# Two attentions, layer one and experts of different groups in one turn

### What is the reference?

```python
x = x + single_head_cross_attention(layernorm(x), ctx)   # 120 keys
p = relu(layernorm(x).mean(tokens) @ Wg1 + bg1) @ Wg2 + bg2
w = softmax(top2(p))                        # 4 experts, per batch
h = layernorm(x)
q, k, v = (h @ sum_e(w[e] * W[e]) + w @ b)  # mixed weights
x = x + softmax(q k' / sqrt(8)) v @ Wo + bo              # 16 heads
x = x + cross_attention(layernorm(x), ctx, mask)         # 16 heads
h = layernorm(x)
g = softmax(top2(h @ router))               # 8 experts, per token
x = x + sum_e(g[e] * (gelu(h @ w1[e] + b1[e]) @ w2[e] + b2[e]))
```

### What was edited?

A turn now holds work of three groups. `ORDER` gives 24 slots: the eight cross attention units of group t - 1 (`d_`), the eight self attention units of group t (`c`), and between them eight slots without a unit, in which layer one of group t + 1 (`a`) is computed and both routings are prepared. Behind the slots come 16 steps of the experts of group t - 1, with the context keys and cross attention queries of group t and the mixed weights, queries and keys of group t + 1 between them. The results of the branch slots lie in the two score banks, so a branch slot waits until the units before it are through. The first and the last turns hold only some of these parts.

The gate is no longer put on the hidden blocks: each expert's output is a sum of its own in PSUM, and VectorE adds it to the result, multiplied by the gate of the token (`accumulate`). The gate broadcasts and the split of the gates into bfloat16 parts are gone; the experts' second bias is one matmul with the transposed gates. `mbig` is made on GpSimd and `mzT` copied by ScalarE instead of VectorE. Both routings take their exponentials together, just before the first Gelu. Self and cross attention have queries and maxima in buffers of their own.

The core of the diff:

```diff
+ORDER = ((1, 0), (1, 1), "ctx", (1, 2), "keys", (1, 3), (1, 4), "scores", (1, 5), "turn", (1, 6), "values",
+         (1, 7), (0, 0), (0, 1), "x", (0, 2), (0, 3), (0, 4), (0, 5), "hidden", (0, 6), "route", (0, 7))
...
+def units_before(k, groups):
+
+    n = sum(isinstance(what, tuple) for what in ORDER[:max(k - 1, 0)])
+    return n if groups[0] is not None else min(n, UNITS)
...
+        def turns(eng, iteration):
+
+            iteration(-1, 0, None, None)
+            iteration(0, 1, 0, None)
+            with eng.Fori(1, NG - 1) as t:
+                iteration(t, t + 1, t, t - 1)
+            iteration(NG - 1, None, NG - 1, NG - 2)
+            iteration(NG, None, None, NG - 1)
...
-
-                if g is None:
-                for n in range(first, end):
-                    dve.wait_ge(h_s, at(g, "h_s", n + 1))
-                    dve.wait_ge(cb_p, at(g, "cb_p", n // FC + 1))
-                    if n >= 2:
-                        dve.wait_ge(y_p, at(g, "y_p", n - 1))
-                    nc.vector.tensor_tensor(hsc[n % 2][:], psS[0][:, 1, :], hid[n % AHEAD][:],
-                                            ALU.mult).then_inc(hs_s, 1)
...
+            def accumulate(t, d_, e):
+
+                dve.wait_ge(y_p, at(d_, "y_p", e + 1))
+                if e == 0:
+                    dve.wait_ge(x_out, at(d_, "x_out", 16))
+                else:
+                    dve.wait_ge(ac_s, at(t, "ac_s", e))
+                so_far = X[3] if e == 0 else X[4]
+                for b in range(GROUP):
+                    last = nc.vector.scalar_tensor_tensor(
+                        out=X[4][:, b, :], in0=psS[e % 2][:, 1, b * P:(b + 1) * P], scalar=wgt[1][:, b, e:e + 1],
+                        in1=so_far[:, b, :], op0=ALU.mult, op1=ALU.add)
+                last.then_inc(ac_s, 1)
...
-            def combine(g, e):
-
-                if e >= 1:
-                    pe.wait_ge(hs_s, at(g, "hs_s", e * FC))
-                mm(psS[0][:, 1, :], sel[:, e, :], mp[:].rearrange("p b t -> p (b t)")).then_inc(cb_p, 1)
...
+            def expert(t, a, c, d_, e):
+
+                if e == 0 and a is not None:
+                    pe.wait_ge(tk[0], at(a, "tk0", 1))
+                if e >= 2:
+                    pe.wait_ge(ac_s, at(t, "ac_s", e - 1))
+                pe.wait_ge(h_s, at(t, "h_s", e * FC + FC))
+                for b in range(GROUP):
+                    for f in range(FC):
+                        n = e * FC + f
+                        last = mm(psS[e % 2][:, 1, b * P:(b + 1) * P], hid[n % AHEAD][:, b * P:(b + 1) * P],
+                                  mo_w2[:, e, f, :], start=f == 0, stop=f == FC - 1)
+                last.then_inc(y_p, 1)
...
+            def iteration(t, a, c, d_):
+                groups = (c, d_)
+                for k in range(STEPS):
+                    j = k - SLOTS
+                    now = unit(k, groups)
+                    if now is not None:
+                        scores(t, a, c, d_, *now)
+                    now = unit(k - 2, groups)
+                    if now is not None:
+                        transpose_probs(t, c, d_, *now)
+                    now = unit(k - 3, groups)
+                    if now is not None:
+                        values(t, c, d_, *now)
+                    end = ending(k, 2, groups)
+                    if end is not None:
+                        output(t, *end)
+                    if d_ is not None and 0 <= j < HN:
+                        hidden(t, c, d_, j)
+                    if d_ is not None and j >= 3 and j % 2 == 1:
+                        expert(t, a, c, d_, (j - 3) // 2)
+                    end = ending(k, 1, groups)
+                    if end is not None:
+                        pe.wait_ge(at_s, at(t, "at_s", batch(*end) + 1))
+                        nc.tensor.transpose(psX[:, 0:P], att[:].rearrange("p h c -> p (h c)"),
+                                            ident[:]).then_inc(at_p, 1)
+                    end = ending(k, 0, groups)
+                    if end is not None:
+                        heads_back(t, *end)
+                    branch(t, a, c, d_, k)
+                    front(t, a, c, d_, j)
+
+            def branch(t, a, c, d_, k):
...
+            def branch(t, a, c, d_, k):
+
+                what = ORDER[k] if k < SLOTS else None
+                if what not in ("ctx", "keys", "scores", "turn", "values", "x", "hidden", "route"):
+                    return
+                if c is not None or d_ is not None:
+
+                    pe.wait_ge(pr_s, at(t, "pr_s", units_before(k, (c, d_))))
...
+                if i < 2:
+
+                    pe.wait_ge(h_s, at(t, "h_s", 0))
+                    pe.wait_ge(ac_s, at(t, "ac_s", 0))
+                pe.wait_ge(pr_s, at(t, "pr_s", units_before(SLOT[(w, n)], (c, d_))))
...
+            def front(t, a, c, d_, j):
+
+                if j == 2 and c is not None:
+                    pe.wait_ge(pt_s, at(t, "pt_s", 2 * UNITS))
+                    pe.wait_ge(ctk_s, at(c, "ctk_s", 1))
...
+                if j == 9 and c is not None:
+                    pe.wait_ge(xqs, at(c, "xqs", 1))
+                    mm(psX[:, :], xb_w[:, 0, :], XQ[:].rearrange("p b t -> p (b t)")).then_inc(qc_p, 1)
```

More of the change, by code:

```diff
@@ L56, with unit, ending, number @@
 UNITS = 2 * GROUP
-LATER = UNITS + 2
-STEPS = LATER + UNITS + 6
 AHEAD = 4
-PARTS = (0, 64, 96)
+PARTS = (0, 32, 64, 96)
+ORDER = ((1, 0), (1, 1), "ctx", (1, 2), "keys", (1, 3), (1, 4), "scores", (1, 5), "turn", (1, 6), "values",
+         (1, 7), (0, 0), (0, 1), "x", (0, 2), (0, 3), (0, 4), (0, 5), "hidden", (0, 6), "route", (0, 7))
+SLOTS = len(ORDER)
+SLOT = {what: k for k, what in enumerate(ORDER)}
+def unit(k, groups):
+    if 0 <= k < SLOTS and isinstance(ORDER[k], tuple) and groups[ORDER[k][0]] is not None:
+        return ORDER[k]
+    return None
+def ending(k, later, groups):
+    for w in range(2):
+        for b in range(GROUP):
+            if groups[w] is not None and SLOT[(w, 2 * b + 1)] + 4 + later == k:
+                return w, b
+    return None
+def number(w, n):
+    return (1 - w) * UNITS + n
+def batch(w, b):
+    return (1 - w) * GROUP + b
+def units_before(k, groups):
+    n = sum(isinstance(what, tuple) for what in ORDER[:max(k - 1, 0)])
+    return n if groups[0] is not None else min(n, UNITS)
 def build(nc, d):
@@ L68, in build @@
     FC = HID // P
+    HN = E1 * FC
+    STEPS = SLOTS + HN + 2
     NG = B // GROUP
@@ L170, in build @@
         kb_b = sb("kb_b", [P, GROUP, 4])
[L171 to L175, removed]
+        nm = [sb(f"nm{i}", [P, GROUP, HEADS]) for i in range(2)]
         sd = [sb(f"sd{i}", [P, 4, P]) for i in range(2)]
@@ L199, in four, with at_slot @@
             return t[:, :].rearrange("p (b c) -> p b c", b=GROUP)
[L201 to L209, removed]
+        def at_slot(what, half):
+            return psS[SLOT[what] % 2][:, half, :]
         consts = sem("consts")
@@ L337, in _ @@
             sp.dma_start(msk_in[:], rows("mask", 0)).then_inc(m_in, 16)
[L338 to L350, removed]
+            next_inputs(0)
+            next_inputs(1)
+            next_mask(0)
+            with sp.Fori(1, NG - 2) as t:
+                next_inputs(t + 1)
+                next_mask(t)
+                result(t, t - 1)
+            next_mask(NG - 2)
+            result(NG - 2, NG - 3)
+            result(NG - 1, NG - 2)
+            result(NG, NG - 1)
             sp.wait_ge(x_out, 16 + 16 * NG)
@@ L406, in branch_a_inputs @@
[L406 to L420, removed]
+                                        ALU.add).then_inc(done, 1)
@@ L427, in _, with top_exp @@
             nc.scalar.activation(wvo[:], psX[:, 0:P], ACT.Copy).then_inc(fold_s, 1)
[L429 to L433, removed]
-                if g is None:
-                    return
-                for n in range(first, end):
[L438 to L442, removed]
+            act.wait_ge(fold_s, 3)
+            def top_exp(g, which):
+                act.wait_ge(tk[which], at(g, f"tk{which}", 3))
+                nc.scalar.activation(le[which][:], ld[which][:], ACT.Exp).then_inc(le_s[which], 1)
             def v_copy(w, src, nk, done):
@@ L589, in front @@
                                              bias=kb_b[:, b, r:r + 1], scale=rmask[:, r:r + 1]).then_inc(k_s, 1)
-                act.wait_ge(v_p, at(a, "v_p", 1))
-                v_copy(0, psO, TOK, v_s)
-            act.wait_ge(fold_s, 3)
-            for s in range(STEPS):
-                branch_a(0, s)
-            front(0, None)
-            with act.Fori(1, NG) as g:
-                attention(g - 1, g)
-                front(g, g - 1)
-            attention(NG - 1, None)
-            front(None, NG - 1)
+                if j == 15 and a is not None:
+                    act.wait_ge(v_p, at(a, "v_p", 1))
+                    v_copy(0, psO, TOK, v_s)
+            turns(act, iteration)
         @block.vector
@@ new lines, in iteration @@
+            def iteration(t, a, c, d_):
```

(193 more changed lines are left out.)

999 lines of the change are left out of this document (453 added, 546 removed).

### Where does the old version spend its time?

One profiled execution on the slowest core, in us unless ns is written; L12 is line 12 of the kernel. 1 busy time (PEld: TensorE's weight loads), 2 busy tenths in 40 slices (PEclk: granted clock), 3 DMA queues, 4 the chain that ended last, 5 costly groups with the idle time before them and its releaser, 6 DMA issues.

```text
span 2040.4 us, 38599 instructions
## 1 busy us (share of the span) xinstructions
PE 1792.4 (88%) x13060; PEld 1155.5 (57%) x13060; DVE 1392.2 (68%) x3634; ACT 1259.9 (62%) x2944; POOL 196.9 (10%) x382
## 2 busy tenths in 40 slices
PE   3789989899898989889899998989989889898988
PEld 2456566565555656456565655656556565555655
DVE  2577676776767767676776767667667776767664
ACT  1655756667575665757567566665757657575663
POOL 1010010101001010010101101010010100102010
PEclk9899998999989899998999999899999999999998
DMA  3000000000000000000000000000000000000000
GB/s 115 4 1 21 0 0 20 0 20 0 0 20 0 20 0 0 20 0 20 0 20 0 0 20 0 20 0 0 20 0 20 0 20 0 0 20 0 6 1 6
DMA packets 36504, 21.05 MB, mean 10 GB/s; under 512 B 10985, under 2 KB 35713, under 8 KB 36225
## 3 DMA queue, kind: packets, MB, share of 16 engines
q1 hardware_dynamic: 36480, 20.76, 3.8%
HBM read 16.56 MB, written 4.19 MB: 10 GB/s over the span
## 4 chain that ended last, share of the span: by engine, by line
issue 82%; POOL 7%; PE 6%; ACT 1%; DVE 1%; POOLq 1%; SPq 1%; DMA 0%; DVEq 0%; ACTq 0%
PE psS L934 4%; POOL rstd L385 3%; POOL XB L390 3%; POOL ve L383 1%; PE psT L1094 1%; SPq L325 0%; PE psO L934 0%; DMA mo_b<-in_mo_b 0%; POOL ve L373 0%; ACT km L588 0%; PE psT L934 0%; PE psX L934 0%; ACT pr L539 0%; DVE nm L775 0%; POOLq L384 0%
## 5 line engine op out<-in xcount | busy, mean ns | idle before, releaser
L775 DVE TENSOR_REDUCE nm<-psS 128x8 f32<-128x1024 f32 (+1 forms) x256 | 303.9, 1187 | 125.3 <-PE psS L934 125.3
L470 ACT ACTIVATE pt<-psT 128x1024 f32<-128x1024 f32 (+1 forms) x256 | 263.4, 1029 | 162.2 <-PE psT L1094 160.8
L934 PE MATMUL psS<-km,qg 32*128 32x480 f32 (+1 forms) x1024 | 307.2, 680 | 39.8 <-ACT pr L542 34.5
L539 ACT ACTIVATE pr<-psS,nm 128x120 f32<-128x120 f32 (+1 forms) x1024 | 289.7, 378 | 69.0 <-DVE nm L780 65.5
L1094 PEld LDWEIGHTS psT<-ident,pr 128*120 128x120 f32 (+1 forms) x2048 | 249.2, 150 | 122.1 <-issue 107.1
L934 PEld LDWEIGHTS psS<-mo_w,hsc 128*128 128x128 f32 x2048 | 264.4, 191 | 78.2 <-issue 68.9
L1094 PE MATMUL psT<-ident,pr 128*120 128x128 f32 (+1 forms) x2048 | 303.8, 297 | 4.2 <-ACT pt L470 4.2
L934 PE MATMUL psS<-XD,mo_w 128*128 128x512 f32 x512 | 285.4, 653 | 16.9 <-ACT hid L441 14.8
L441 ACT ACTIVATE hid<-psS,mo_b 128x512 f32<-128x512 f32 x256 | 174.3, 687 | 190.2 <-PE psS L934 189.8
L934 PE MATMUL psS<-mo_w,hsc 128*128 128x128 f32 x2048 | 268.8, 276 | 0.0
L830 DVE TENSOR_TENSOR hsc<-psS,hid 128x512 f32<-128x512 f32 x256 | 174.8, 688 | 119.2 <-PE psS L934 116.3
(11 more groups left out here) (174 smaller groups left out, 2372.5 us busy)
## 6 DMA issues: line engine op xcount, KB each, us to landing
X<-in_x SPq DMA_DIRECT2D x16, 256.0 KB, 3.6
out_x<-X SPq DMA_DIRECT2D x16, 256.0 KB, 2.3
ctx_in<-in_ctx SPq DMA_DIRECT2D x16, 240.0 KB, 3.3
msk_in<-in_mask SPq DMA_DIRECT2D x16, 240.0 KB, 3.4
mo_w<-in_mo_w SPq DMA_DIRECT2D x2, 1024.0 KB
ff_w<-in_ff_w SPq DMA_DIRECT2D x1, 768.0 KB
sel<-in_sel SPq DMA_DIRECT2D x1, 512.0 KB
xa_w<-in_xa_w SPq DMA_DIRECT2D x1, 256.0 KB
```

The costliest lines, as they stand in the source:

```text
L470: nc.scalar.activation(pt[n % 2][0:nk], psT[0:nk].rearrange("p a (h t) -> p (a h) t", t=P), ACT.Copy).then_inc(pt_s, 1)
L539: nc.scalar.activation(pr[n % 2][:, 4 + r, 0:nk], psS[n % 2][:, 1, r * nk:(r + 1) * nk], ACT.Exp, bias=nm[:, n // 2, h:h + 1])
L775: nc.vector.tensor_reduce(m.rearrange("p (a h) -> p a h", a=2), src, AX_X, ALU.max, negate=True).then_inc(nm_s, 1)
L934: return nc.tensor.matmul(out, lhsT, rhs, start=start, stop=stop, **kw)
```

### How fast was the old version?

| what | value |
| --- | --- |
| median of three runs | 2034.05 us |
| the profiled execution, its own time | 2042.25 us |
| its span in the profile | 2040.4 us |
| mean granted TensorE clock | 0.944 of full speed |
| TensorE matmul busy | 1792.4 us, 88% |
| VectorE busy | 1392.2 us, 68% |
| ScalarE busy | 1259.9 us, 62% |
| GpSimd busy | 196.9 us, 10% |

### What was predicted before the run?

TensorE was taken to bound the kernel, at 122.7 us a group, though not densely. Start-up 73, half-filled turns 70 and 70, and 15 turns of 112 us (1,680) gave 1,893, rounded up to 1,900 us, range 1,840 to 1,985.

### What happened to the run time?

The kernel now needs 7.6% more time.

The changed kernel takes 2188.89 us (median of four runs, 2184.99 to 2191.92) against 2033.78 us: 1.0761 times the time before, with a 95% interval of 1.0737 to 1.0785. It is 155 us slower. The profiled execution took 2191.92 us, its span is 2190.1 us and its mean granted clock 0.881, where it was 0.944.

The account below looks back on a forecast made before the run.

Parts of the forecast that it names:

- That 8 of 18 us of idle and half-clock time a turn would come back: Around layer one, last cross attention heads and self attention's start: filling these stretches returns 8 of about 18 us a group.
- That taking away the gate broadcasts saves TensorE 3 us a turn: Gate applied to the result instead: broadcasts of 48.6 us in all go, or 3 us a group.
- That a turn takes 112 us: A full turn: 122.7 - 8 - 3 = about 112 us; 15 such turns are 1,680 us.
- That the ends cost 73 + 70 + 70 us: Outside the 15 full turns: start-up about 73 us, half-filled turns at either end an estimated 70 us each.
- the skew: Spreading groups over turns: it adds ends, 17 stages of work instead of 16.
- The way to the other side: Eight slots without attention units leave one in flight, clock falls: turn 124 us, time 2,075 us; slower by over 0.2%: 0.09.

### Why was the prediction wrong?

The main cause of the slowdown is that TensorE stands still before the steps of the chain that ends a batch: 155 us in all, 51 us before the change. ScalarE and VectorE work through their queues in order, and in the changed kernel both serve the exponentials and maxima of the newest unit first. With ScalarE's copy of the transposed heads alone put ahead of the exponentials the kernel took 2128.4 us, with VectorE's addition that ends a batch put ahead of the maxima too 2069.2 us: 121 of the 155 us. The forecast of 1,900 us never looked at the order inside a slot.

Only the second of these edits undoes what the change did to a queue that held TensorE up. Before the change the addition stood ahead of the maxima for both attentions. The copy stood ahead of the exponentials for self attention alone, and of the 68.7 us of stands for it in the changed kernel 68.2 are cross attention's, whose copy stood behind them before the change as well, at 15.5 us of stands. What changed for it is what TensorE has to do ahead of the output matmul: the timeline shows these stands in slots without a unit (1.97 and 1.11 us in one turn) and three slots behind one (1.25 us). That the slots without a unit made the old order dear is read from the program and this timeline. One run bears it out in part: two more slots without work moved one output matmul of self attention into a slot without a unit, and its stands rose from 0.5 to 12.7 us. Whether the kernel before would gain from the same place of cross attention's copy was not tried.

- *That 8 of 18 us of idle and half-clock time a turn would come back:* the step that failed; the loss nearly doubled instead. Worked out from windows over nine turns (idle, plus half of the time at half clock), the loss was 18.8 us a turn before, as predicted, and 34.2 us after: idle rose from 12.7 to 19.6 us, half clock from 12.1 to 29.2 us. With the copy and the addition both put first it is 25.3 us. Filling the gaps of the old schedule opened new ones where units and slots without a unit alternate.
- *That taking away the gate broadcasts saves TensorE 3 us a turn:* borne out in that their row is gone. What remains of a turn without the loss fell by more, from 104 to 97 us in the same nine turns; the rest of the 7 us was not taken apart. VectorE's accumulation cost no more than the scaling of the hidden blocks (143.9 us busy in all, 174.8 before).
- *That a turn takes 112 us:* it took 129.3. Fifteen turns are 260 us over the forecast. With the copy and the addition both put first a turn takes 121.1 us, 1.6 us less than before (by the thirteen full turns 122.2 against 123.1), so even then the stages that were filled returned little.
- *That the ends cost 73 + 70 + 70 us:* they cost 2190.1 - 15 x 129.3 = 251 us, 38 more than forecast. The kernel before has 2040.4 - 15 x 122.7 = 200 us outside of 15 periods, so the skew itself costs 51 us, about a third of the loss against the old kernel; the other 99 us are 15 x 6.6 us. By the thirteen full turns alone, 131.3 us against 123.1, it is 43 and 107 us.
- *The way to the other side* (a slot without a unit leaves one unit in flight, VectorE and ScalarE in turn, clock falls, 124 us a turn, 2,075 us): the direction, the engines and the clock were right. How much of the loss is one unit in flight was not separated. Two more empty slots a turn cost about 29 us in all, 0.9 us each; by that price eight would cost some 7 us a turn, an estimate, and a turn grew by 6.6. So it may hold a large part of the loss beside the order in the queues; the two edits of the order do not rule it out. A slower kernel got a chance of 0.09, too little for a schedule whose in-order queues had not been followed through one slot.

The rest that the two edits of the queues do not return is 34 us by the medians and 18.5 us by the profiled spans (2058.9 against 2040.4); by the spans it is the ends, 2058.9 - 15 x 121.1 = 242 us or 42 more than before, less 15 x 1.6 = 24 us in the turns. What stays open is why a turn still loses 25 us with both instructions put first, and so why the skew gains next to nothing there; no run was made for that.

### What carries over to other kernels?

When work of several groups is interleaved, follow one slot through every queue: an instruction that another engine is waiting for belongs ahead of one that itself still has to wait. An order that cost little in one schedule can cost much in the next, so follow also what did not change. Idle time of a schedule is not a stock that filling returns; each new alternation of engines can make idle time of its own. Stretches at half clock came behind some of the new stops of TensorE, but taking 68 us of stops away did not raise the mean clock (0.881, then 0.871), while the next edit did (0.905): what a stop costs beside its own length has to be measured. A skew by one more turn has a price at both ends, to be taken from the first and the last turns, not from the mean.
